# Second feed-forward product in seven block products in place of eight, with its outputs two by two and added in place

**Trace summary.** How to read it: one execution, slowest core, us unless ns; L and a number is a source line. 1 busy time by engine, 2 the same in 40 slices (tenths; PEclk the granted TensorE clock), 3 DMA queues, 4 the chain that set the end, 5 groups by cost and what they waited for, 6 DMA issues and landing times.

```text
span 700.8 us, 10965 instructions
## 1 busy us (share of the span) xinstructions
PE 685.8 (98%) x3708; PEld 541.2 (77%) x3708; DVE 434.1 (62%) x699; ACT 295.7 (42%) x624; POOL 209.2 (30%) x167
## 2 busy tenths in 40 slices
PE   5999999999999999999999999999999999999996
PEld 5896786868778686877868687786868778686886
DVE  5565665747666574766657476765647676564644
ACT  5754344361434436243443624344362434435321
POOL 3743233233304223330422333042233304220200
PEclk9999999999999999999999999999999999999999
DMA  9976525333352633335263333526333352611011
GB/s 317 325 190 184 133 76 172 95 110 85 135 132 75 175 91 116 77 135 132 75 176 90 122 72 133 132 75 179 87 127 71 130 132 76 179 28 62 15 61 61
DMA packets 43215, 84.70 MB, mean 121 GB/s; under 512 B 11345, under 2 KB 23073, under 8 KB 39577
## 3 DMA queue, kind: packets, MB, share of 16 engines
q1 hardware_dynamic: 42761, 83.64, 40.9%
q10 hardware_dynamic: 432, 0.77, 0.3%
HBM read 50.96 MB, written 33.18 MB: 120 GB/s over the span
## 4 chain that ended last, share of the span: by engine, by line
PE 93%; DMA 3%; SPq 1%; ACT 1%; POOL 1%; DVE 1%; issue 0%; ACTq 0%; POOLq 0%
PE late L925 20%; PE late L927 18%; PE late L926 18%; PE evens L1136 8%; PE early L1016 4%; PE early L1039 3%; PE early L925 2%; PE early L926 2%; PE early L927 2%; PE evens L1060 2%; PE odds L1060 2%; PE odds L925 2%; PE odds L926 1%; PE odds L927 1%; PE late L964 1%; PE late L977 1%
## 5 line engine op out<-in xcount | busy, mean ns | idle before, releaser
L487 POOL TENSOR_TENSOR x1T_lo<-x1T,x1T_hi 128x512 fp32r<-128x512 f32 x64 | 79.7, 1278 | 174.6 <-ACT x1T_hi L624 174.6
L455 POOL TENSOR_TENSOR xT_lo<-xT,xT_hi 128x512 fp32r<-128x512 f32 x60 | 87.3, 1484 | 136.4 <-DVE xT_hi L736 136.4
L751 DVE TENSOR_TENSOR hT_lo<-hT,hT_hi 128x512 fp32r<-128x512 f32 x64 | 46.1, 722 | 95.8 <-ACT hT_hi L576 95.8
L925 PE MATMUL late<-x1T_hi,w1T_hi 128*128 128x512 f32 x256 | 104.2, 407 | 0.0
L927 PE MATMUL late<-x1T_hi,w1T_lo 128*128 128x512 f32 x256 | 101.0, 394 | 0.0
L926 PE MATMUL late<-x1T_lo,w1T_hi 128*128 128x512 f32 x256 | 100.9, 394 | 0.0
L925 PE MATMUL late<-hT_hi,w2T_hi 128*128 128x512 f32 (+1 forms) x248 | 98.6, 398 | 0.1
L927 PE MATMUL late<-hT_hi,w2T_lo 128*128 128x512 f32 (+1 forms) x248 | 97.0, 391 | 0.0
L926 PE MATMUL late<-hT_lo,w2T_hi 128*128 128x512 f32 (+1 forms) x248 | 97.0, 391 | 0.0
L591 ACT ACTIVATE probs<-early 120x512 f32<-120x512 f32 x128 | 66.1, 603 | 52.7 <-PE early L1039 52.0
L747 DVE TENSOR_REDUCE neg_max<-early 128x4 f32<-128x480 f32 x128 | 75.2, 651 | 7.9 <-PE early L1016 7.0
(11 more groups left out here) (213 smaller groups left out, 1185.9 us busy)
## 6 DMA issues: line engine op xcount, KB each, us to landing
outT_dram<-outT SPq DMA_DIRECT2D x64, 256.0 KB, 2.1
xT<-xT_dram SPq DMA_DIRECT2D x15, 1024.0 KB, 5.2
q_stack<-q_kept SPq DMA_DIRECT2D x30, 384.0 KB, 5.8
q_kept<-wo SPq DMA_DIRECT2D x30, 256.0 KB, 2.4
late_keysT<-ctxT_dram SPq DMA_DIRECT2D x17, 240.0 KB, 2.6
q_kept<-wq SPq DMA_DIRECT2D x15, 256.0 KB, 2.8
keys<-ctx_dram SPq DMA_DIRECT2D x16, 240.0 KB, 6.6
k_stack<-k_kept SPq DMA_DIRECT2D x30, 90.0 KB, 2.1
```

The costliest lines, as they stand in the source:

```text
L455: nc.gpsimd.tensor_tensor(xT_lo[:, c, :], xT[p][:, c, :], xT_hi[:, c, :].bitcast(fp32), SUB).then_inc(x_split, 1)
L487: nc.gpsimd.tensor_tensor(x1T_lo[:, c, :], x1T[:, c, :], x1T_hi[:, c, :].bitcast(fp32), SUB).then_inc(x1_split, 1)
L751: nc.vector.tensor_tensor(hT_lo[:, c, :], hT[:, c % 2, :], hT_hi[:, c, :].bitcast(fp32), SUB).then_inc(h_split, 1)
L925: nc.tensor.matmul(out, w_hi, m_hi, start=first and n == 0, stop=False)
```

**Old kernel.**

| what | value |
|---|---|
| time, median of 3 runs | 704.35 us (704.25 to 705.78) |
| time of the profiled execution | 702.64 us |
| its span | 700.8 us |
| TensorE matmuls busy | 685.8 us, 98%, x3708 |
| TensorE weight loads busy | 541.2 us, 77% |
| VectorE busy | 434.1 us, 62% |
| ScalarE busy | 295.7 us, 42% |
| GpSimd busy | 209.2 us, 30% |
| granted TensorE clock | full in all 40 slices |
| ScalarE, one 128x512 Relu of h from PSUM | 692 ns |
| ScalarE, one 128x512 rounding of x1T | 620 ns |

**Task.**

```python
# x (16, 512, 512), ctx (16, 120, 512), all float32; 8 heads of 16
def layer0(Q, K, V, W_q, W_k, W_v, W_o, w1, b1, w2, b2):
    Qh, Kh, Vh = heads(Q @ W_q), heads(K @ W_k), heads(V @ W_v)
    scores = einsum('bqhd,bkhd->bhqk', Qh, Kh) / sqrt(16)
    attn = softmax(scores, axis=-1)
    ctx = einsum('bhqk,bkhd->bqhd', attn, Vh).reshape(b, lq, 128)
    X = Q + ctx @ W_o
    h = relu(X @ w1.T + b1)              # 512 -> 512
    return h @ w2.T + b2 + X             # 512 -> 512, the product that changes

def layer1(H_real, H_fake):
    weights = softmax(einsum('brd,bfd->brf', H_real, H_fake), axis=-1)
    return H_real + einsum('brf,bfd->brd', weights, H_fake)

x = layer0(x, ctx, ctx, ...)
x = layer1(x, ctx)
```

**Modification.** The four blocks of h (two chunks by 256 queries each) and the four of w2 are combined as in Strassen's scheme, in the form with shared sums. The split weights become seven: three blocks and four sums, built once, on GpSimd. Per batch, four sums of h are formed (`sum_h`, `sum_last_h`), each of seven factors is rounded and its remainder formed, and `down(n)` multiplies them; products 4 to 6 add into PSUM banks that already hold one. The results are put together from u1, u2 and u3 and x1T, with b2 added to x1T ahead (`bias_x1`). q of the next batch moves behind the weighted values, outputs 2 and 3 behind the second four head scores, and an output is added into x2T in place, which is what is stored. The last batch runs the same seven products and then its late attention in halves. Buffers share space: w2 is loaded into rows of `probs`, later in the prologue than before.

```diff
+W11, W12, W22, S1, S2, S3, S4 = range(7)
+PRODUCTS = [(W11, 0, 0, False), (S1, 1, 1, False), (S2, 2, 2, False), (S3, 3, 3, False),
+            (W12, 0, 0, True), (W22, 1, 3, True), (S4, 2, 1, True)]
+PLACES = [0, 1, 3, 2, 0, 1, 2]
...
-        w2T_hi, w2T_lo = split("w2T", [PART, CHUNKS, DIM])
+        w2_hi, w2_lo = split("w2", [PART, 7, DIM])
...
+        def block_of(t, i, j):
+            return t[:, 2 * i:2 * i + 2, HALVES[j]]
+        def as_block(t):
+            return t.rearrange("p (c q) -> p c q", c=2)
+        w2_sums = [as_block(probs[:, 7, :]), block_of(w2T, 0, 1), as_block(probs[:, 6, :]), block_of(w2T, 1, 0)]
+        w2_whole = [block_of(w2T, 0, 0), block_of(w2T, 1, 0), block_of(w2T, 1, 1)] + w2_sums
+        h_first, h_next = as_block(inv_sum[:, :]), block_of(hT, 0, 1)
+        h_whole = [block_of(hT, 0, 0), h_first, h_first, h_next, block_of(hT, 1, 0), block_of(hT, 0, 0), block_of(hT, 1, 1)]
+        u1, u2, u3 = as_block(probs[:, 2, :]), as_block(probs[:, 0, :]), as_block(probs[:, 1, :])
...
-        out_banks = [odds, late[1], evens, odds]
-        half_banks = [[late[0], early[0], early[1], early[2]], [early[3], evens, odds, late[1]]]
+        out_banks = [odds, late[1], late[0], odds]
+        wo_banks = [late[0], late[1], early[2], odds]
+        half_banks = [[late[0], evens, odds, late[1]], [early[2], early[0], early[3], early[1]]]
...
+            def sum_w2():
+                pool.wait_ge(w2_loaded, 16)
+                nc.gpsimd.tensor_tensor(w2_sums[0], block_of(w2T, 0, 1), block_of(w2T, 1, 1), ADD).then_inc(w2_summed, 1)
+                nc.gpsimd.tensor_tensor(w2_sums[2], block_of(w2T, 0, 0), block_of(w2T, 0, 1), SUB).then_inc(w2_summed, 1)
+                pool.wait_ge(w2_summed, 2)
+                nc.gpsimd.tensor_tensor(w2_sums[1], w2_sums[0], block_of(w2T, 0, 0), SUB).then_inc(w2_summed, 1)
+            def sum_last_w2():
+                pool.wait_ge(w2_summed, 3)
+                pool.wait_ge(w2_rounded, 2)
+                nc.gpsimd.tensor_tensor(w2_sums[3], block_of(w2T, 1, 0), w2_sums[1], SUB).then_inc(w2_summed, 1)
+            def split_w2(n):
+                pool.wait_ge(w2_rounded, n + 1)
+                nc.gpsimd.tensor_tensor(as_block(w2_lo[:, n, :]), w2_whole[n], as_block(w2_hi[:, n, :]).bitcast(fp32), SUB).then_inc(w2_split, 1)
...
+                def split_late_h(n):
+                    place = PLACES[n]
+                    pool.wait_ge(h_rounded, 7 * b + n + 1)
+                    nc.gpsimd.tensor_tensor(as_block(hT_lo[:, place, :]), h_whole[n], as_block(hT_hi[:, place, :]).bitcast(fp32), SUB).then_inc(h_late_split, 1)
+                def sum_last_h():
+                    pool.wait_ge(h_summed, 3 * b + 3)
+                    pool.wait_ge(h_split, 3 * b + 1)
+                    nc.gpsimd.tensor_tensor(block_of(hT, 0, 0), block_of(hT, 1, 0), h_next, SUB).then_inc(h_last_summed, 1)
+                def begin_x2(n, i, j):
+                    if n == 0:
+                        pool.wait_ge(u2_done, b + 1)
+                    nc.gpsimd.tensor_tensor(block_of(x2T, i, j), u2, block_of(x1T, i, j), ADD).then_inc(x2_begun, 1)
+                def finish_corner():
+                    pool.wait_ge(u3_done, b + 1)
+                    nc.gpsimd.tensor_tensor(block_of(x2T, 1, 1), block_of(x2T, 1, 1), u3, ADD).then_inc(corner_done, 1)
...
+                if first:
+                    for n in range(3):
+                        split_w2(n)
+                    pool.wait_ge(w2_split, 3)
+                    sum_last_w2()
+                    for n in range(3, 7):
+                        split_w2(n)
...
+                    sum_w2()
+                    pool.wait_ge(pv_mm, 2)
                     for j in range(2):
                         nc.gpsimd.memset(v_home[3][j], 1.0).then_inc(group_ones_set, 1)
                 if has_late:
+                    split_late_h(2)
+                    sum_last_h()
                     pool.wait_ge(keys_rounded, b + 1)
                     nc.gpsimd.tensor_tensor(keys_lo[:, :], keys[p][:, :], keys_hi[:, :].bitcast(fp32), SUB).then_inc(keys_split, 1)
                     pool.wait_ge(keys_split, b + 1)
+                    for n in range(4, 7):
+                        split_late_h(n)
+                    begin_x2(0, 1, 0)
+                    begin_x2(1, 0, 1)
+                    finish_corner()
...
-                    if first:
-                        act.wait_ge(group_k_kept[c], 48)
                     if first and c == 0:
                         act.wait_ge(small_loaded, 16 * 3)
-                    if c >= 2 or not first:
-                        act.wait_ge(h_split, CHUNKS * b + c - 1)
-                    nc.scalar.activation(hT[:, c % 2, :], late[c % 2][:, :], ACT.Relu, bias=b1[:, c:c + 1])
-                    nc.scalar.activation(hT_hi[:, c, :], late[c % 2][:, :], ACT.Relu, bias=b1[:, c:c + 1]).then_inc(h_rounded, 1)
+                    nc.scalar.activation(hT[:, c, :], late[c % 2][:, :], ACT.Relu, bias=b1[:, c:c + 1]).then_inc(h_done, 1)
+                def round_h(n):
+                    if n == 0:
+                        act.wait_ge(h_done, CHUNKS * b + 2)
+                    if 1 <= n <= 3:
+                        act.wait_ge(h_summed, 3 * b + n)
+                    if n >= 4:
+                        act.wait_ge(down_mm, 7 * b + n - 3)
+                    if n == 5:
+                        act.wait_ge(h_last_summed, b + 1)
+                    if first and n < 4:
+                        act.wait_ge(group_k_kept[PLACES[n]], 48)
+                    nc.scalar.copy(as_block(hT_hi[:, PLACES[n], :]), h_whole[n]).then_inc(h_rounded, 1)
+                def copy_u1():
+                    act.wait_ge(down_mm, 7 * b + 1)
+                    nc.scalar.copy(u1, as_block(early[0][:, :])).then_inc(u1_copied, 1)
+                def bias_x1():
+                    for c in range(CHUNKS):
+                        act.wait_ge(x1_split, CHUNKS * b + c + 1)
+                        nc.scalar.activation(x1T[:, c, :], x1T[:, c, :], ACT.Identity, bias=b2[:, c:c + 1]).then_inc(x1_biased, 1)
...
+                if first:
+                    for n in range(3, 6):
+                        round_w2(n)
                 if not first:
                     late_exps(b - 1)
                 relu(0)
+                if first:
+                    round_w2(6)
+                bias_x1()
                 if not first:
                     round_late_probsT(b - 1)
                 if has_early:
                     copy_maxima()
-                for c in range(1, 3):
-                    relu(c)
+                relu(1)
+                round_h(0)
+                round_h(1)
+                relu(2)
                 if has_early:
-                    for i in range(HEADS):
+                    for i in range(4):
                         exp(i)
                 relu(3)
+                if has_early:
+                    for i in range(4, HEADS):
+                        exp(i)
+                round_h(2)
+                if has_early:
+                    part_evens()
+                round_h(3)
+                if not has_early:
+                    act.wait_ge(out_mm, CHUNKS * b)
+                round_keys()
                 if has_next:
                     round_q(a + 1, late[0])
-                if has_early:
-                    part_evens()
-                else:
-                    act.wait_ge(out_mm, CHUNKS * b)
-                round_keys()
+                copy_u1()
+                for n in range(4, 7):
...
-                def split_h(c):
-                    dve.wait_ge(h_rounded, CHUNKS * b + c + 1)
-                    nc.vector.tensor_tensor(hT_lo[:, c, :], hT[:, c % 2, :], hT_hi[:, c, :].bitcast(fp32), SUB).then_inc(h_split, 1)
-                def x2(c, half=None):
-                    bank = late[(c + 1) % 2] if half is None else half_banks[half][c]
-                    queries, width = QUERIES_OF[half], len(TILES_OF[half]) * PART
-                    dve.wait_ge(down_mm, CHUNKS * b + c + 1 + CHUNKS * (half or 0))
-                    if first and c in (0, 2):
-                        dve.wait_ge(group_v_kept[1 + c // 2], 32)
-                    nc.vector.scalar_tensor_tensor(x2T[:, c, queries], bank[:, 0:width], b2[:, c:c + 1], x1T[:, c, queries], ADD, ADD).then_inc(x2_done, 1)
+                def sum_h(n):
+                    if n == 0:
+                        dve.wait_ge(h_done, CHUNKS * b + 2)
+                        nc.vector.tensor_tensor(h_first, h_next, block_of(hT, 0, 0), SUB).then_inc(h_summed, 1)
+                    elif n == 1:
+                        dve.wait_ge(h_done, CHUNKS * b + CHUNKS)
+                        dve.wait_ge(h_split, 3 * b + 2)
+                        nc.vector.tensor_tensor(h_first, block_of(hT, 1, 1), h_next, SUB).then_inc(h_summed, 1)
+                    else:
+                        dve.wait_ge(h_summed, 3 * b + 2)
```

(219 more changed lines are left out.)

56 lines of the change are left out of this document (27 added, 29 removed).

**Outcome.** The kernel now needs 8.0% more time.

The kernel after the change takes 759.95 us (median of 4 runs, 756.29 to 765.89), against 704.3 us before: ratio 1.0798, 95% interval 1.0725 to 1.0871. It is 8% slower where the prediction had it 1.6% faster. The profiled execution has a span of 754.5 us, with a mean granted TensorE clock of 0.986.

The account below looks back on a forecast made before the run. TensorE was taken to set the pace (busy 98%, 93% of the chain). 704.35 - 18 (products) + 4.5 (waits) + 4 (prologue, last batch) gave about 695 us; likeliest 693.0, range 686.5 to 701.5.

Parts of the forecast that it names:

- The seven products cost 10.1 us per batch, the old product 11.2: Second product on TensorE: 84 matmuls of 256 columns at 0.120 us replace 48 of 512 columns at 0.233 us.
- the forecast 1.1: TensorE time saved per batch by the new second product, 17 us over the fifteen full batches.
- VectorE, ScalarE and GpSimd have room by their busy shares: New side work per batch fits, with ScalarE 42%, VectorE 62% and GpSimd 30% busy, though the order gets tight.
- VectorE's new pieces cost 0.7 us each, as the old ones did: Side work per batch: VectorE gains four pieces of 0.7 us each.
- 0.3 us of waits per batch: Allowance for TensorE waiting on the sum before the sixth product, first two outputs, last exponentials and outputs: 4.5 us in all.
- The strongest way to the other side: Sums on VectorE, ScalarE and GpSimd over 1.3 us late every batch, ending near 708 us; chance of slower 0.09.
- Prologue and tail: Prologue loses about 1 us; last batch loses 3 us to lost softmax interleaving and sums, but gains about 1.4 in products.

**Why the prediction was wrong.**

**The main cause of the measured outcome:** the new scheme runs VectorE and GpSimd on SBUF data at the same time, and each then holds the other up, at three places of a step where TensorE waits for VectorE: before the last block of the first feed-forward product (the last up block), before W_o, and, in some steps, before the sixth of the seven products. VectorE's 128x512 remainder of h took 1.78 us beside GpSimd's remainders of x and 0.69 us without; GpSimd's pieces took 1.67 to 1.73 us where they met VectorE's and 1.29 where they did not. Letting GpSimd begin its remainders of x after VectorE's second output add, with nothing else changed, took the kernel from 759.95 to 729.97 us. With VectorE's rounding of x moved behind that add in place of this (GpSimd follows it), the kernel took 726.52 us. With GpSimd's three late adds cut to 8 elements as well, 708.37 us, and with VectorE's output adds ahead of a sum of h that had collided too, 701.63 us. That is 58.3 us in three steps, against a loss of 55.7 us. Only for the first 33.4 us is the result whole: the last two kernels leave out terms of it, and with them work of GpSimd that the change needs.

- **The seven products cost 10.1 us per batch, the old product 11.2.** Right. In the kernel after, the 256-column matmuls start 0.12 us apart, and in its undisturbed steps the 84 of them run without a gap. In the kernel without repeated waits (and without GpSimd's late adds) a step took 40.09 us against 40.77 before: 0.7 us of the forecast 1.1. Where the other 0.4 us per step went was not tried.
- **VectorE, ScalarE and GpSimd have room by their busy shares.** The shares were right and the wrong measure. VectorE went from 62 to 72%, GpSimd from 30 to 53%, neither full. What costs is that both are busy at the same moment on data in SBUF.
- **VectorE's new pieces cost 0.7 us each, as the old ones did.** This is the step that failed. The mean of 0.72 us before the change came from four remainders per step, of which two ran while GpSimd was idle, one started 0.17 us ahead of GpSimd's work on x (it took 0.68 us, and GpSimd's first piece 1.67), and one started when a piece of GpSimd's was almost done (0.78 us). The change put two of them behind a sum that directly follows the rounding of x, the piece that lets GpSimd start its 6.3 us of work on x. Each took 1.1 us more, which put 2.2 us in front of the output add that the last up block waits for. The two halves of attnT's remainder took 2.34 us beside GpSimd's late adds, 0.75 us before the change, and W_o waited 0.8 us on average. The third remainder of h started within 0.03 us of GpSimd's remainder of the keys in twelve of the thirteen full steps. In four of them it took 1.8 us in place of 0.68, and in just these TensorE waited 1.1 us for the sum u3, which comes behind it on VectorE; in the kernel with only GpSimd's late adds cut, the same held for seven of the thirteen.
- **0.3 us of waits per batch.** The prediction named the last up block, the values, and the sum with the fourth product (u3) that the sixth waits for. It was right on the first and the third, missed W_o, and the size was about a tenth of the real one: 2.5 us before the last up block, 0.8 before W_o, and 1.1 for u3 in four of thirteen full steps, 51 us in all. Before the values TensorE's matmuls had no repeated wait in the kernel after; that came, with 0.9 to 1.1 us, once GpSimd's work on x was moved later. The strongest way to the other side, waits of over 1.3 us per batch, was therefore what happened, more than twice over, and its chance of 0.09 was too low for a step whose side work grew on three engines.
- **TensorE's clock was not in the sum at all.** Before the change the granted clock was full in every full step. After it, in five of thirteen full steps of the profiled execution, the idle 2.5 us before the last up block were followed by matmuls at 1.2 GHz, 0.43 us apart in place of 0.23, and such a step took 45.0 us against 43.6. The differences from run to run fit this: of the four runs the shortest, 756.29 us, had the highest mean clock, 0.986, and the longest, 765.89 us, the lowest, 0.975. The Trainium skill has this in "TensorE: Matmul & The Clock Gate", section "HAM oscillation — how this bites in real kernels": waits between groups of matmuls can send the clock down again and again. The trace agrees in that the clock fell by the same wait again and again, though not in every step. With the long wait gone, the mean clock of the profiled executions was 0.993 to 0.995, about that of the kernel before in the same series (0.994 to 0.998), and no full step had a stretch at 1.2 GHz.
- **Prologue and tail.** The first late maximum comes 4.3 us later (97.30 against 93.04 us) where 1 us was forecast, the step behind the full ones is 0.7 us longer, and the part from the last maximum to the end 1.0 us longer (39.7 against 38.7) where some 1.6 us net were forecast. All of this is small beside the 47.7 us lost in the thirteen full steps.

The form of the collision is in the Trainium skill, "SBUF — State Buffer", section "Who interferes with whom": a VectorE instruction with two SBUF inputs contends with a GpSimd instruction that reads SBUF, the port pair that the two share is an exclusive lock, and issue order decides who blocks. The single records of the trace agree: GpSimd's first piece of the work on x runs from 197.87 to 199.55 us, and VectorE's remainder, which starts at 198.31, ends 0.55 us behind it, at 200.09. GpSimd's second piece ends at 201.23, and VectorE's next remainder again 0.55 us behind it, at 201.78. VectorE's output adds with one input in PSUM kept their 0.68 us beside the same work. By that rule the diff could have been searched for pieces that may meet; how long they wait comes from the trace.

**What to carry to other kernels.**

Before adding elementwise work to VectorE and GpSimd, lay the two streams of a step over each other and mark the pieces whose inputs all lie in SBUF; where two meet, charge the later one with what is left of the other's current piece. A duration read from a profile holds only for the neighbours that it had there. Put work that feeds TensorE ahead of the instruction that sets the other engine going, or let the other engine wait: here one such wait, without any work removed, was worth 30 of 760 us. And price a wait on TensorE above its length where it may also take the clock: here such a step lost some 1.4 us more.

**What was not expected of the hardware.**

- Adding a wait to an engine made the kernel 4% faster (759.95 to 729.97 us), since GpSimd's early start had been bought with VectorE's time.
- An idle stretch of 2.5 us on TensorE was followed by about 3 us at 1.2 GHz in five of thirteen full steps and by none in the other eight. The same wait in the kernel with the late adds cut (clock 0.971) did so in nine of thirteen. What decides it in a given step was not tried.
- Where VectorE's third remainder of h and GpSimd's remainder of the keys start within 0.03 us of each other, the outcome differs from step to step: 1.82 us for VectorE and 1.29 for GpSimd, or 0.68 and 1.84. The recorded starts do not tell which of the two it will be.
- Cutting GpSimd's late adds brought 8.9 us alone, and 18.2 us when the other collision was already relieved: the gains are not independent while another wait in the step can take them back.
